# A four-layer model on eight cores: the opening reordered, and 32-row operands in its relative attention

## The chip, the cores and the metric

The kernel runs on all 8 NeuronCores of one Trainium2 chip (two dies of four cores). Each core has TensorE (PE in the profile, PEld for its weight loads), VectorE (DVE), ScalarE (ACT), GpSimd (POOL) and SyncE (SP), which run their own instruction lists and wait for each other through semaphores. DMAs are issued here from the lists of SP and ACT and move over 16 DMA engines. The metric is the device time in microseconds of the slowest core. Each core does the whole first part of the model for all 8 sequences and keeps one sequence for the rest, so no core waits for another.

## The reference, cut to what matters

Four layers follow one another, each an attention and a feed-forward part, with layer norms between them. The change is in the first part alone, attention with relative positions (8 sequences, 512 positions, 16 heads of width 8):

```
q, k, val = heads(x @ Wq + bq), heads(x @ Wk + bk), heads(x @ Wv + bv)
pos = (sinusoid(S, D) @ Wp + bp) split into heads
content_score = einsum('bhsp,bhtp->bhst', q + u, k)
pos_score     = relative_shift(einsum('bhsp,htp->bhst', q + v, pos))
out = softmax((content_score + pos_score) / sqrt(8)) @ val, then @ Wo + bo
```

## The kernel before, in words

Attention is done head by head, 8 x 16 = 128 heads, each as 4 row tiles of 128 queries against 512 keys. The 16 heads of a sequence stand in 4 groups of 4 members. One operand tile of 128 rows (`qu`, `qv`, `kk`, one per group) holds the 4 members, 32 rows each: a head of width 8 is stored in 4 pieces, since every number is split into a high and a low half-precision part (`split`, on GpSimd, L864 and L873), and 8 x 4 = 32.

A matmul over all 128 rows would sum over four heads. So one of its two operands is masked: `mask` (L880, GpSimd) copies `kk` with the rows of the other members set to zero into `own_k`, once per head, and the opening makes 16 masked position tables `pos` (L810, DVE).

Per row tile of a head the work is this. `position` (L918 and L919): two matmuls give 640 columns of position scores in `p_ps`. `keep` (L1026): ACT copies them to `pc`. After 4 row tiles `write` (L1032) stores the head to a scratch in HBM (1280 KB, ACT's DMA queue), and SP reads it back slanted by one column per row (L901, 1024 KB, `rel`): this is the relative shift. `content` (L929): one matmul into `c_ps`. `score` (L1061): DVE adds the two and takes the row minimum. `exps` (L1019): ACT. `turn` (L937): four transposes on PE, `turned` (L1068) copies them on DVE. After each 4 heads `values` (L949) multiplies by the values, in four column strips of 32.

Every engine walks the same list of steps, i = -6 to 130. In step i the positions of head i+5 are made (`AHEAD` = 5), head i+4 is written, head i+1 is scored and head i is turned. Three `rel` buffers (`RINGS`) and three `pc` buffers (`KEPT`) bound how far transfers run ahead. `attention_schedule` puts the shared jobs into steps: q, k and v projections (L958, L960, L963: PE into the one buffer `m_ps`; ACT takes q and k out at L993, GpSimd splits them; DVE takes v out at L1077), `sum` (L966) and `out` (L970). PE does a step's jobs after its row tile 2, ACT at the step's end. All nine jobs of sequence 0 stand in the first step, -6, ahead of any position matmul.

The opening is two blocks that are each ended by a barrier of all engines. In `model`, SP loads `x` (2048 KB) and five small tables, waits for them, and DVE makes `ident_b` (L2206). In `relative_attention`, SP loads eleven tables (L781); PE and DVE wait for all eleven (`loaded`), make the position table (L787 to L805) and mask it 16 times (L808, L810). Then the main block begins.

Of the kernel before, what the change touches and what calls it, by code (L numbers as in the profile page):

```python
# [15 lines left out]
P = 128  # L16
# [697 lines left out]
EXS = 3  # L714
OWNS = 3

# [33 lines left out]

def relative_attention(nc, m, tag, a, scratch):

# [4 lines left out]
    with nc.cleanup_on_exit():  # L757
# [6 lines left out]
        bqu_sum, bqv_sum = sb("bqu_sum", [P, GROUPS]), sb("bqv_sum", [P, GROUPS])  # L764
        pos = [sb(f"pos{h}", [P, S + 2], F16) for h in range(H)]
        lo_of_q, lo_of_k = marks[:, 0:1], marks[:, 1:2]
        bk = lambda j: cols[:, 3, j:j + 1]
        with nc.cleanup_on_exit():
            wp, feat = sb("wp", [P, GROUPS, P]), sb("feat", [P, S])
            full = [sb(f"pos_full{j}", [P, S]) for j in range(GROUPS)]  # L770
            high, split = ([sb(f"pos_{n}{j}", [P, S], F16) for j in range(GROUPS)] for n in ("high", "split"))
# [3 lines left out]
            consts = ((wq, "WqS"), (wk, "WkS"), (wo, "WoS"), (wv, "Wv"), (bv, "bv_rows"), (spread, "spread"),  # L775
                      (cols, "cols"), (marks, "marks"), (bo, "bo"), (wp, "WpS"), (feat, "feat"))
            with nc.Block() as block:
                @block.sync
                def _(sp):
                    for dst, src in consts:  # L780
                        sp.dma_start(dst[:], a[src]).then_inc(loaded, 16)  # L781

                @block.tensor
# [6 lines left out]
                def _(dve):  # L790
# [26 lines left out]
        own_k = [sb(f"own_k{u}", [P, S], F16) for u in range(OWNS)]  # L817
        vals = [sb(f"vals{u}", [P, TB, (H + 1) * VC]) for u in range(2)]
# [11 lines left out]
        o_ps, m_ps = ps("o", [P, S]), ps("m", [P, S])  # L830
        names = ("zeroed", "made", "used", "full_ready2", "high_ready2", "split_ready2", "vals_ready", "own_k_ready", "p_ready",
                 "pc_ready", "c_ready", "s_ready", "ex_ready", "t_ready", "et_ready", "pv_ready", "osb_ready", "ln_ready",
                 "rec_ready", "on_ready", "x_ready")
        zeroed, made, used, full_ready, high_ready, split_ready, vals_ready, own_k_ready, p_ready, \
            pc_ready, c_ready, s_ready, ex_ready, t_ready, et_ready, pv_ready, osb_ready, ln_ready, \
# [9 lines left out]
        with nc.Block() as block:  # L845
            @block.gpsimd
            def _(pool):
# [8 lines left out]
                def split(operand):  # L856

                    kind, b, j = operand
                    n = operand_at[operand]
                    dst, mark = {"qu": (qu, lo_of_q), "qv": (qv, lo_of_q), "k": (kk, lo_of_k)}[kind]  # L860
                    pool.wait_ge(full_ready, n + 1)
                    if n >= 2:
                        pool.wait_ge(split_ready, n - 1)
                    nc.gpsimd.tensor_scalar(high[n % 2][:], full[n % 2][:], mark, None, ALU.mult).then_inc(high_ready, 1)  # L864
                    pool.wait_ge(high_ready, n + 1)
                    if b >= 1:

                        g = (b - 1) * H + MEMBERS * (j + 1)
                        if kind == "k":
                            pool.wait_ge(own_k_ready, g)  # L870
                        else:
                            pool.wait_ge(c_ready if kind == "qu" else p_ready, TB * g)
                    nc.gpsimd.tensor_tensor(dst[j][:, 0:S], full[n % 2][:], high[n % 2][:], ALU.add).then_inc(split_ready, 1)  # L873

                def mask(g):
                    b, j, c = head_of(g)
                    pool.wait_ge(split_ready, operand_at["k", b, j] + 1)
                    if g >= OWNS:
                        pool.wait_ge(c_ready, TB * (g - OWNS + 1))
                    nc.gpsimd.tensor_scalar(own_k[g % OWNS][:], kk[j][:], marks[:, 2 + c:3 + c], None, ALU.mult).then_inc(own_k_ready, 1)  # L880

                for i in range(first, last + 1):
                    if i >= 0 and i + OWNS < HEADS:
                        mask(i + OWNS)
                    for job in steps.get(i, ()):
                        if job[0] == "q":
                            split(("qu", *job[1:]))
                            split(("qv", *job[1:]))
                        elif job[0] == "k":
                            split(job)  # L890
                    if i == first:
                        for g in range(OWNS):
                            mask(g)

# [15 lines left out]
            def _(pe):  # L910
                def position(g, t):
                    b, j, _ = head_of(g)
# [6 lines left out]
                    nc.tensor.matmul(p_ps[:, S:S + WIN - own], qv[j][:, t * P + 1:(t + 1) * P + 1], pos[g % H][:, 1:1 + WIN - own],  # L919
                                     start=True, stop=True).then_inc(p_ready, 1)  # L920

                def content(g, t):
                    b, j, _ = head_of(g)
                    if t == 0:
                        pe.wait_ge(split_ready, operand_at["qu", b, j] + 1)
# [27 lines left out]
                def shared(job):  # L953
# [34 lines left out]
            def _(act):  # L988
# [1194 lines left out]
def model(nc, a):  # L2183
# [9 lines left out]
    scratch = [nc.dram_tensor(f"scratch{u}", [S * WIN], F32).ap() for u in range(AHEAD)]  # L2193
    with nc.cleanup_on_exit():
        loaded = nc.alloc_semaphore("model_loaded")
        with nc.Block() as block:
            @block.sync
            def _(sp):
                for dst, name in ((m.xt, "x"), (m.ident, "ident"), (m.mean_w, "mean_w"), (m.center_w, "center_w"), (m.eps, "eps"), (m.hm, "hm")):
                    sp.dma_start(dst[:], a[name]).then_inc(loaded, 16)  # L2200
                sp.wait_ge(loaded, 6 * 16)

            @block.vector
            def _(dve):
                dve.wait_ge(loaded, 6 * 16)
                nc.vector.tensor_copy(m.ident_b[:], m.ident[:])  # L2206
# [136 lines left out]
```

## Time and profile before

| | |
|---|---|
| time, median of 3 runs | 2871.56 us (2862.41 to 2886.21) |
| the profiled execution | 2846.84 us, span 2844.8 us |
| spans of the eight cores | 2810.8 to 2844.8 us |
| PE, DVE, ACT, POOL busy | 76%, 67%, 62%, 45% of the span |
| main block of relative attention | from 38.7 us to about 1082 us |
| DMA, mean over the span | 133 GB/s; in that block about 310 GB/s |

The page is of the slowest core. Its list of slices shows the DMA engines at 90% or more from the second to the fourteenth of 40 slices, and mostly at 20% or less after that. The chain that ended last reaches back only to the last layer norm, so it says nothing about the first part; the stages there are read from windows of the span.

### The profile page before, as it was taken

The numbers are of one execution on the slowest core, as the hardware profiler recorded it, in microseconds if no ns is written. First come the engines' busy times: TensorE is split into PE (matmuls) and PEld (weight loads), VectorE is DVE, ScalarE is ACT, GpSimd is POOL, SyncE is SP. The second block draws the span as 40 slices with busy tenths as digits, with TensorE's granted clock in tenths as the row PEclk, the third lists the DMA queues.
The fourth block names the chain that finished last, engine by engine and source line by source line (L and its number), as shares of the span: only waits on it lengthen the run. The fifth ranks groups of instructions, "written<-read, shape, count | busy, mean of one in ns | idle before, by whom it ended". The sixth has DMA issues, their size and how long they took to land. (4 is left out here: it accounts for less than half of the span.)

```text
span 2844.8 us, 49660 instructions; the slowest of 8 cores (2810.8 to 2844.8 us)
## 1 busy us (share of the span) xinstructions
PE 2172.9 (76%) x17282; PEld 1261.9 (44%) x17330; DVE 1911.2 (67%) x3203; ACT 1752.4 (62%) x3536; POOL 1288.7 (45%) x837
## 2 busy tenths in 40 slices
PE   3688888788888887577777777695878888798855
PEld 1244444344444442344444444373655555465532
DVE  1377676667767674299999999324856758576641
ACT  1678777778878765466666666333756656565512
POOL 3344544445454413288888888101423425233220
PEclk7799999999999998799999999796989989899966
DMA  1899999999999980111111100202222222223100
GB/s 54 270 311 318 313 297 303 301 292 320 325 310 314 314 273 3 24 25 13 28 13 28 13 13 2 63 10 83 58 78 71 68 65 71 70 51 88 31 6 19
DMA packets 191108, 377.42 MB, mean 133 GB/s; under 512 B 19718, under 2 KB 38028, under 8 KB 188940
## 3 DMA queue, kind: packets, MB, share of 16 engines
q1 hardware_dynamic: 123276, 206.46, 26.9%
q10 hardware_dynamic: 67584, 167.78, 17.5%
q8 instruction: 140, 2.29, 0.3%
q14 instruction: 108, 0.88, 0.1%
HBM read 161.84 MB, written 168.03 MB: 116 GB/s over the span
## 5 line engine op out<-in xcount | busy, mean ns | idle before, releaser
L673 POOL TENSOR_TENSOR l1a_prob<-l1a_ex,l1a_rec 128x1024 f32<-128x1024 f32 x256 | 514.8, 2011 | 105.0 <-ACT l1a_rec L641 105.0
L1061 DVE CUSTOM_DVE_ANT_0 l0a_s<-l0a_cps_psum,l0a_rel 128x512 f32<-128x512 f32 x512 | 350.3, 684 | 293.0 <-PE l0a_cps_psum L929 184.7
L1026 ACT ACTIVATE l0a_pc<-l0a_pps_psum 128x640 f32<-128x640 f32 x512 | 358.0, 699 | 154.1 <-PE l0a_pps_psum L919 153.8
L1019 ACT ACTIVATE l0a_ex<-l0a_s,l0a_ntop 128x512 f32<-128x512 f32 x512 | 365.6, 714 | 73.6 <-DVE l0a_ntop L1061 70.8
L1068 DVE COPY l0a_et<-l0a_tps_psum 128x512 f32<-128x512 f32 x512 | 352.8, 690 | 44.2 <-PE l0a_tps_psum L937 41.8
L633 ACT ACTIVATE l1a_ex<-l1a_s_psum 128x1024 f32<-128x1024 f32 x256 | 262.2, 1025 | 194.9 <-PE l1a_s_psum L567 194.6
L604 DVE TENSOR_REDUCE l1a_top<-l1a_s_psum 128x128 bf16<-128x1024 f32 x256 | 310.9, 1215 | 26.1 <-PE l1a_s_psum L560 26.1
L937 PE MATMUL l0a_tps_psum<-model_ident,l0a_ex 128*128 128x128 f32 x2048 | 317.3, 279 | 3.7 <-DVE l0a_et L1068 3.0
L611 DVE TENSOR_REDUCE l1a_total<-l1a_ex 128x128 f32<-128x1024 f32 x256 | 309.5, 1209 | 2.4 <-ACT l1a_ex L633 2.4
L864 POOL TENSOR_SCALAR l0a_high<-l0a_x,l0a_marks 128x512 f16<-128x512 f32 x96 | 150.0, 1563 | 336.4 <-ACT l0a_x L993 336.4
L880 POOL TENSOR_SCALAR l0a_own_k<-l0a_kk,l0a_marks 128x512 f16<-128x512 f16 x128 | 199.4, 1563 | 200.9 <-PE l0a_cps_psum L929 200.9
L567 PE MATMUL l1a_s_psum<-l1a_top,l1a_minus 128*128 128x512 bf16 x512 | 156.6, 388 | 160.5 <-DVE l1a_top L604 160.5
L918 PE MATMUL l0a_pps_psum<-l0a_pos,l0a_qv 128*128 128x128 f16 (+3 forms) x512 | 162.3, 317 | 142.4 <-ACT l0a_pc L1026 125.6
L937 PEld LDWEIGHTS l0a_tps_psum<-model_ident,l0a_ex 128*128 128x128 f32 x2048 | 248.8, 144 | 47.7 <-DVE l0a_et L1068 6.6
L1930 ACT ACTIVATE l2fa_ex<-l2fa_s_psum,l2fa_ntop,l2fa_scq 128x128 f32<-128x128 f32 x384 | 170.3, 455 | 123.0 <-DVE l2fa_ntop L2018 123.0
L1964 POOL TENSOR_TENSOR l2fa_ksum<-l2fa_cos_partk,l2fa_sin_partk 128x512 f32<-128x512 f32 x48 | 65.4, 1364 | 387.9 <-DVE l2fa_sin_partk L1993 309.3
L929 PE MATMUL l0a_cps_psum<-l0a_own_k,l0a_qu 128*128 128x512 f16 x512 | 201.3, 393 | 33.1 <-DVE l0a_ntop L1061 33.0
L918 PEld LDWEIGHTS l0a_pps_psum<-l0a_pos,l0a_qv 128*128 128x128 f16 x512 | 49.9, 98 | 307.8 <-ACT l0a_pc L1026 233.7
L560 PE MATMUL l1a_s_psum<-l1a_own_q,l1a_kk 128*128 128x128 f16 x2048 | 158.2, 221 | 25.7 <-DMA l1a_own_q<-l1a_q_lo 25.5
L560 PEld LDWEIGHTS l1a_s_psum<-l1a_own_q,l1a_kk 128*128 128x128 f16 x2048 | 137.7, 99 | 87.0 <-issue 26.7
L582 PE MATMUL l1a_o_psum<-l1a_prob,l1a_own_v 128*32 128x128 f32 x4096 | 166.6, 281 | 3.2 <-POOL l1a_prob L673 3.2
L919 PE MATMUL l0a_pps_psum<-l0a_pos,l0a_qv 128*128 128x512 f16 (+3 forms) x512 | 160.8, 314 | 0.0
(340 smaller groups left out, 4213.5 us busy)
## 6 DMA issues: line engine op xcount, KB each, us to landing
scratch<-l0a_pc ACTq DMA_DIRECT2D x128, 1280.0 KB, 9.9
l0a_rel<-scratch SPq DMA_DIRECT2D x128, 1024.0 KB, 9.5
l2fa_swappedk<-l2fa_rawk SPq DMA_DIRECT2D x192, 64.0 KB, 2.0
l2fa_swappedq<-l2fa_rawq SPq DMA_DIRECT2D x192, 64.0 KB, 2.0
l2f_wqkv<-in_L_ffn_Wqkv SPq DMA_DIRECT2D x6, 1536.0 KB
l2f_vev<-l2fa_v SPq DMA_DIRECT2D x48, 128.0 KB, 2.3
l1f_w<-in_L_ffn_w SPq DMA_DIRECT2D x16, 256.0 KB, 6.0
l2f_wo<-in_L_ffn_Wo SPq DMA_DIRECT2D x6, 512.0 KB
```

Of the source, the lines that this page charges most:

```text
L560: last = nc.tensor.matmul(s_ps[n % SLOTS][:, b, :], kk[g % 2][:, ts(b * TB + k, P)], own_q[c][:, ts(b * TB + q, P)], start=(b % HALF == 0) ...
L604: nc.vector.tensor_reduce(top[n % SLOTS][:], s_ps[n % SLOTS][:].rearrange("p b q -> p q b"), AX.X, ALU.max).then_inc(top_ready, 1)
L611: nc.vector.tensor_reduce(total[n % EXS][:], ex[n % EXS][:], AX.X, ALU.add).then_inc(total_ready, 1)
L633: nc.scalar.activation(ex[n % EXS][:], s_ps[n % SLOTS][:].rearrange("p b q -> p q b"), ACT.Exp, scale=inv_scale).then_inc(ex_ready, 1)
L673: nc.gpsimd.tensor_tensor(prob[n % PROBS][:].rearrange("p b q -> p q b"), ex[n % EXS][:], rec[n % EXS][:].rearrange("p (q b) -> p q b", b= ...
L918: nc.tensor.matmul(p_ps[:, S - own:S], qv[j][:, t * P:(t + 1) * P], pos[g % H][:, 2 + S - own:2 + S], start=True, stop=True)
L929: nc.tensor.matmul(c_ps[t % 2][:], qu[j][:, ts(t, P)], own_k[g % OWNS][:], start=True, stop=True).then_inc(c_ready, 1)
L937: done = nc.tensor.transpose(t_ps[k % 2][:, ts(t, P)], ex[g % EXS][t][:, ts(k, P)], m.ident[:])
L1019: nc.scalar.activation(ex[g % EXS][t][:], s[t][:], ACT.Exp, scale=-1.0, bias=ntop[:, g % 2, t:t + 1]).then_inc(ex_ready, 1)
L1026: nc.scalar.activation(pc[g % KEPT][:, t, :], p_ps[:, first_col:first_col + WIN], ACT.Copy).then_inc(pc_ready, 1)
L1061: nc.vector.tensor_tensor_reduce(s[t][:], c_ps[t % 2][:], rel[g % RINGS][:, t, :], 1.0, 3.0e38, ALU.add, ALU.min, ntop[:, g % 2, t:t + 1]) ...
L1068: nc.vector.tensor_copy(et[g % MEMBERS][k][:], t_ps[k % 2][:]).then_inc(et_ready, 1)
```

## The change

It has two parts. In the opening, the first block is gone: its six loads are issued from ACT's queue, while SP issues first the four tables that the position table needs; PE and DVE wait for those four (`loaded`) and, at the end, for the other thirteen (`rest_loaded`). The jobs of sequence 0 are spread over steps -6 to 2. In the matmuls, `position` and `content` take the 32 rows of their own member from both operands, so that no masked copies are made: `mask`, `own_k` and the 16 masked tables go (4 position tables stay).

```diff
-    steps = {-AHEAD - 1: [("v", 0)] + [(kind, 0, j) for j in range(GROUPS) for kind in ("q", "k")]}
+    steps = {-AHEAD - 1: [("q", 0, 0), ("k", 0, 0)], -AHEAD: [("v", 0)]}
+    for j in range(1, GROUPS):
+        steps[2 * j - 2 - AHEAD + 1] = [("q", 0, j)]
+        steps[2 * j - 1 - AHEAD + 1 + (j == GROUPS - 1)] = [("k", 0, j)]
...
+            consts = ((wp, "WpS"), (feat, "feat"), (cols, "cols"), (marks, "marks"))
+            late = ((wq, "WqS"), (wk, "WkS"), (wv, "Wv"), (bv, "bv_rows"), (spread, "spread"), (bo, "bo"), (wo, "WoS"))
...
+                    for dst, src in late[:3]:
+                        sp.dma_start(dst[:], a[src]).then_inc(rest_loaded, 16)
+                @block.scalar
+                def _(act):
+                    for dst, src in shared_consts:
+                        act.dma_start(dst[:], src).then_inc(rest_loaded, 16)
+                    for dst, src in late[3:]:
+                        act.dma_start(dst[:], a[src]).then_inc(rest_loaded, 16)
...
                     for j in range(GROUPS):
+                        nc.vector.memset(pos[j][:, 0:2], 0.0)
                         dve.wait_ge(high_ready, j + 1)
-                        nc.vector.scalar_tensor_tensor(out=split[j][:], in0=high[j][:], scalar=lo_of_k, in1=full[j][:],
+                        nc.vector.scalar_tensor_tensor(out=pos[j][:, 2:], in0=high[j][:], scalar=lo_of_k, in1=full[j][:],
-                    for h in range(H):
-                        nc.vector.memset(pos[h][:, 0:2], 0.0)
-                        dve.wait_ge(split_ready, h // MEMBERS + 1)
-                        nc.vector.tensor_scalar(pos[h][:, 2:], split[h // MEMBERS][:], marks[:, 2 + h % MEMBERS:3 + h % MEMBERS],
-                                                None, ALU.mult)
                     dve.wait_ge(bias_ready, 2)
+                    dve.wait_ge(rest_loaded, REST)
+                    nc.vector.tensor_copy(m.ident_b[:], m.ident[:])
...
-                    if i >= 0 and i + OWNS < HEADS:
-                        mask(i + OWNS)
...
+                    of = slice(ROWS * c, ROWS * (c + 1))
-                    nc.tensor.matmul(p_ps[:, S - own:S], qv[j][:, t * P:(t + 1) * P], pos[g % H][:, 2 + S - own:2 + S], start=True, stop=True)
+                    nc.tensor.matmul(p_ps[:, S - own:S], qv[j][of, t * P:(t + 1) * P], pos[j][of, 2 + S - own:2 + S], start=True, stop=True)
...
-                        pe.wait_ge(own_k_ready, g + 1)
-                    nc.tensor.matmul(c_ps[t % 2][:], qu[j][:, ts(t, P)], own_k[g % OWNS][:], start=True, stop=True).then_inc(c_ready, 1)
+                    nc.tensor.matmul(c_ps[t % 2][:], qu[j][of, ts(t, P)], kk[j][of, :], start=True, stop=True).then_inc(c_ready, 1)
```

TensorE at the start of the main block, before (`m_psum` is the jobs' buffer, `pps_psum` the position scores):

```order
L963 MATMUL l0a_m_psum<-l0a_wv,model_xt 128x128 x4
L958 MATMUL l0a_m_psum<-model_xt,l0a_wq 128x512
L960 MATMUL l0a_m_psum<-model_xt,l0a_wk 128x512
L958 MATMUL l0a_m_psum<-model_xt,l0a_wq 128x512
L960 MATMUL l0a_m_psum<-model_xt,l0a_wk 128x512
L958 MATMUL l0a_m_psum<-model_xt,l0a_wq 128x512
L960 MATMUL l0a_m_psum<-model_xt,l0a_wk 128x512
L958 MATMUL l0a_m_psum<-model_xt,l0a_wq 128x512
L960 MATMUL l0a_m_psum<-model_xt,l0a_wk 128x512
L918 MATMUL l0a_pps_psum<-l0a_pos,l0a_qv 128x128
L919 MATMUL l0a_pps_psum<-l0a_pos,l0a_qv 128x512
```

The same place in the changed kernel (its L954, L956, L959, L914 and L915 are L958, L960, L963, L918 and L919 before):

```order
L954 MATMUL l0a_m_psum<-model_xt,l0a_wq 128x512
L956 MATMUL l0a_m_psum<-model_xt,l0a_wk 128x512
L914 MATMUL l0a_pps_psum<-l0a_pos,l0a_qv 128x128
L915 MATMUL l0a_pps_psum<-l0a_pos,l0a_qv 128x512
L914 MATMUL l0a_pps_psum<-l0a_pos,l0a_qv 128x256
L915 MATMUL l0a_pps_psum<-l0a_pos,l0a_qv 128x384
L914 MATMUL l0a_pps_psum<-l0a_pos,l0a_qv 128x384
L915 MATMUL l0a_pps_psum<-l0a_pos,l0a_qv 128x256
L959 MATMUL l0a_m_psum<-l0a_wv,model_xt 128x128 x4
L914 MATMUL l0a_pps_psum<-l0a_pos,l0a_qv 128x512
```

Two jobs instead of nine stand ahead of the first position matmul; v moved behind row tile 2 of head 0, and one q or k job stands at that place in each of the next four heads.

SyncE's loads before, in the second block of the opening (the first block's six stand ahead of them):

```order
L781 DMA l0a_wq<-in_L_attn_WqS 128x512
L781 DMA l0a_wk<-in_L_attn_WkS 128x512
L781 DMA l0a_wo<-in_L_attn_WoS 128x512
L781 DMA l0a_wv<-in_L_attn_Wv 128x128
L781 DMA l0a_bv<-in_L_attn_bv_rows 128x128
L781 DMA l0a_spread<-in_L_attn_spread 128x128
L781 DMA l0a_cols<-in_L_attn_cols 128x20
L781 DMA l0a_marks<-in_L_attn_marks 128x6
L781 DMA l0a_bo<-in_L_attn_bo 128x1
L781 DMA l0a_wp<-in_L_attn_WpS 128x512
L781 DMA l0a_feat<-in_L_attn_feat 128x512
```

SyncE's loads in the changed kernel, where ACT's list begins with `model_xt<-in_x` and nine more:

```order
L785 DMA l0a_wp<-in_L_attn_WpS 128x512
L785 DMA l0a_feat<-in_L_attn_feat 128x512
L785 DMA l0a_cols<-in_L_attn_cols 128x20
L785 DMA l0a_marks<-in_L_attn_marks 128x6
L787 DMA l0a_wq<-in_L_attn_WqS 128x512
L787 DMA l0a_wk<-in_L_attn_WkS 128x512
L787 DMA l0a_wv<-in_L_attn_Wv 128x128
```

The four tables that the position table needs moved from places 13, 14, 16 and 17 of SP's seventeen loads to its head.

## Rows read from the trace of the kernel before

**Rows 1.** Stages: window, length, busy time by engine (instructions), clock, DMA share, GB/s.

```profile
core 6: us, PE busy (x) PEld busy (x) DVE busy (x) ACT busy (x) POOL busy (x), PEclk, DMA share, GB/s
2.00:10.00 8.00, 0.00 (x0) 0.00 (x0) 0.00 (x0) 0.00 (x0) 0.00 (x0) 1.00 0.92 268
...
38.70:72.30 33.60, 18.49 (x25) 5.96 (x26) 0.69 (x1) 8.73 (x12) 29.03 (x29) 0.50 0.00 0
...
78.60:91.00 12.40, 5.78 (x18) 1.21 (x18) 0.00 (x0) 5.63 (x8) 3.90 (x3) 0.50 0.68 214
91.00:114.00 23.00, 15.78 (x49) 5.76 (x47) 8.15 (x23) 14.52 (x22) 3.12 (x2) 0.51 1.01 316
...
200.00:900.00 700.00, 583.70 (x3520) 300.37 (x3516) 495.18 (x1134) 542.10 (x868) 324.15 (x227) 0.97 0.98 310
```

**Rows 2.** DMA queues (packets, MB, share) and issues (count, size, us to landing), 200 to 900 us.

```profile
q10 hardware_dynamic: 48469, 120.33, 51.7%
q1 hardware_dynamic: 48243, 95.80, 46.2%
...
scratch<-l0a_pc ACTq DMA_DIRECT2D x91, 1280.0 KB, 9.8
l0a_rel<-scratch SPq DMA_DIRECT2D x92, 1024.0 KB, 9.6
```

**Rows 3.** Waits, 200 to 900 us: waiting engine and line, releaser: us, times, longest.

```profile
DVE l0a_s L1061 <- DMA l0a_rel<-scratch: 71.1, 27, 6.2
...
PEld l0a_o_psum L949 <- issue: 16.0, 90, 0.3
```

**Rows 4.** Timeline of the opening: start, duration, engine, line, operation, shapes, idle before.

```profile
0.74 0.39 SPq L2200 DMA_DIRECT2D model_xt<-in_x  x1
...
12.16 0.23 DVE L2206 CAST model_ident_b<-model_ident 128x128 bf16<-128x128 f32 x1 [12.16 <-DMA model_hm<-in_hm]
...
17.71 0.43 SPq L781 DMA_DIRECT2D l0a_feat<-in_L_attn_feat  x1
22.20 0.16 DVE L792 TENSOR_TENSOR l0a_bqu_sum<-l0a_cols 128x4 f32<-128x4 f32 x1 [9.81 <-DMA l0a_feat<-in_L_attn_feat]
...
30.85 2.73 DVE L805 SCALAR_TENSOR_TENSOR l0a_pos_split<-l0a_pos_high,l0a_marks,l0a_pos_full 128x512 f16<-128x512 f16 x4
...
37.60 0.35 DVE L810 TENSOR_SCALAR l0a_pos<-l0a_pos_split,l0a_marks 128x512 f16<-128x512 f16 x1
```

**Rows 5.** Timeline from the main block's start to the second write of the scratch.

```profile
38.70 2.05 PE L963 MATMUL l0a_m_psum<-l0a_wv,model_xt 128*128 128x128 f32 x8 [9.90 <-PEq L768]
...
40.84 1.28 ACT L1035 ACT_TABLE_LOAD   x1 [40.84 <-POOL l0a_vals L854]
...
43.78 0.69 ACT L993 ACTIVATE l0a_x<-l0a_m_psum,l0a_bqu 128x512 f32<-128x512 f32 x1 [1.65 <-PE l0a_m_psum L958]
...
48.99 1.15 POOL L873 TENSOR_TENSOR l0a_qv<-l0a_x,l0a_high 128x512 f16<-128x512 f32 x1
...
72.25 0.31 PE L918 MATMUL l0a_pps_psum<-l0a_pos,l0a_qv 128*128 128x128 f16 x1
...
78.56 0.39 ACTq L1032 DMA_DIRECT2D scratch<-l0a_pc  x1
...
84.66 0.37 ACTq L1032 DMA_DIRECT2D scratch<-l0a_pc  x1
```

**Rows 6.** Timeline of DVE: the first score of head 3.

```profile
119.50 0.69 DVE L1061 CUSTOM_DVE_ANT_0 l0a_s<-l0a_cps_psum,l0a_rel 128x512 f32<-128x512 f32 x1 [2.49 <-DMA l0a_rel<-scratch]
```

**Rows 7.** Timeline of PE in the steady stretch: values, a job, one row tile.

```profile
504.67 1.06 PE L949 MATMUL l0a_o_psum<-l0a_et,l0a_vals 128*32 128x512 f32 x8
...
974.15 1.02 PE L966 MATMUL l0a_m_psum<-l0a_osb,l0a_spread 128*128 128x512 f32 x2
975.01 0.38 PE L929 MATMUL l0a_cps_psum<-l0a_own_k,l0a_qu 128*128 128x512 f16 x1
...
975.95 0.38 PE L929 MATMUL l0a_cps_psum<-l0a_own_k,l0a_qu 128*128 128x512 f16 x1
```

More of the change, by code:

```diff
@@ L714 @@
 EXS = 3
-OWNS = 3
 LAG = 2
@@ L748, in attention_schedule, with relative_attention @@
     return steps, {job: n for n, job in enumerate(jobs)}, {operand: n for n, operand in enumerate(operands)}
-def relative_attention(nc, m, tag, a, scratch):
+def relative_attention(nc, m, tag, a, scratch, shared_consts):
     inv_scale = 1.0 / float(HD) ** 0.5
@@ L764, in relative_attention @@
         bqu_sum, bqv_sum = sb("bqu_sum", [P, GROUPS]), sb("bqv_sum", [P, GROUPS])
-        pos = [sb(f"pos{h}", [P, S + 2], F16) for h in range(H)]
+        pos = [sb(f"pos{j}", [P, S + 2], F16) for j in range(GROUPS)]
+        rest_loaded = sem("rest_loaded")
+        REST = 16 * (7 + len(shared_consts))
         lo_of_q, lo_of_k = marks[:, 0:1], marks[:, 1:2]
@@ L770, in relative_attention @@
             full = [sb(f"pos_full{j}", [P, S]) for j in range(GROUPS)]
-            high, split = ([sb(f"pos_{n}{j}", [P, S], F16) for j in range(GROUPS)] for n in ("high", "split"))
+            high = [sb(f"pos_high{j}", [P, S], F16) for j in range(GROUPS)]
             pos_ps = [ps(f"pos{j}", [P, S]) for j in range(GROUPS)]
@@ L774, in relative_attention @@
                 sem(n) for n in ("loaded", "bias_sum", "bias_ready", "pos_made", "full_ready", "high_ready", "split_ready"))
-            consts = ((wq, "WqS"), (wk, "WkS"), (wo, "WoS"), (wv, "Wv"), (bv, "bv_rows"), (spread, "spread"),
-                      (cols, "cols"), (marks, "marks"), (bo, "bo"), (wp, "WpS"), (feat, "feat"))
+            consts = ((wp, "WpS"), (feat, "feat"), (cols, "cols"), (marks, "marks"))
+            late = ((wq, "WqS"), (wk, "WkS"), (wv, "Wv"), (bv, "bv_rows"), (spread, "spread"), (bo, "bo"), (wo, "WoS"))
             with nc.Block() as block:
@@ L816, in relative_attention @@
         full, high = [sb(f"x{u}", [P, S]) for u in range(2)], [sb(f"high{u}", [P, S], F16) for u in range(2)]
-        own_k = [sb(f"own_k{u}", [P, S], F16) for u in range(OWNS)]
         vals = [sb(f"vals{u}", [P, TB, (H + 1) * VC]) for u in range(2)]
@@ L830, in relative_attention @@
         o_ps, m_ps = ps("o", [P, S]), ps("m", [P, S])
-        names = ("zeroed", "made", "used", "full_ready2", "high_ready2", "split_ready2", "vals_ready", "own_k_ready", "p_ready",
+        names = ("zeroed", "made", "used", "full_ready2", "high_ready2", "split_ready2", "vals_ready", "p_ready",
                  "pc_ready", "c_ready", "s_ready", "ex_ready", "t_ready", "et_ready", "pv_ready", "osb_ready", "ln_ready",
                  "rec_ready", "on_ready", "x_ready")
-        zeroed, made, used, full_ready, high_ready, split_ready, vals_ready, own_k_ready, p_ready, \
+        zeroed, made, used, full_ready, high_ready, split_ready, vals_ready, p_ready, \
             pc_ready, c_ready, s_ready, ex_ready, t_ready, et_ready, pv_ready, osb_ready, ln_ready, \
@@ L868, in split @@
                         g = (b - 1) * H + MEMBERS * (j + 1)
[L869 to L872, printed above, removed]
+                        pool.wait_ge(p_ready if kind == "qv" else c_ready, TB * g)
                     nc.gpsimd.tensor_tensor(dst[j][:, 0:S], full[n % 2][:], high[n % 2][:], ALU.add).then_inc(split_ready, 1)
[L875 to L880, printed above, removed]
                 for i in range(first, last + 1):
-                    if i >= 0 and i + OWNS < HEADS:
-                        mask(i + OWNS)
                     for job in steps.get(i, ()):
@@ L890, in _ @@
                             split(job)
-                    if i == first:
-                        for g in range(OWNS):
-                            mask(g)
             @block.sync
@@ L911, in position @@
                 def position(g, t):
-                    b, j, _ = head_of(g)
+                    b, j, c = head_of(g)
+                    of = slice(ROWS * c, ROWS * (c + 1))
                     if t == 0:
@@ L917, in position @@
                     own = P * (t + 1)
-                    nc.tensor.matmul(p_ps[:, S - own:S], qv[j][:, t * P:(t + 1) * P], pos[g % H][:, 2 + S - own:2 + S], start=True, stop=True)
-                    nc.tensor.matmul(p_ps[:, S:S + WIN - own], qv[j][:, t * P + 1:(t + 1) * P + 1], pos[g % H][:, 1:1 + WIN - own],
+                    nc.tensor.matmul(p_ps[:, S - own:S], qv[j][of, t * P:(t + 1) * P], pos[j][of, 2 + S - own:2 + S], start=True, stop=True)
+                    nc.tensor.matmul(p_ps[:, S:S + WIN - own], qv[j][of, t * P + 1:(t + 1) * P + 1], pos[j][of, 1:1 + WIN - own],
                                      start=True, stop=True).then_inc(p_ready, 1)
                 def content(g, t):
-                    b, j, _ = head_of(g)
+                    b, j, c = head_of(g)
+                    of = slice(ROWS * c, ROWS * (c + 1))
                     if t == 0:
-                        pe.wait_ge(split_ready, operand_at["qu", b, j] + 1)
-                        pe.wait_ge(own_k_ready, g + 1)
+                        pe.wait_ge(split_ready, max(operand_at["qu", b, j], operand_at["k", b, j]) + 1)
                     if TB * g + t >= 2:
                         pe.wait_ge(s_ready, TB * g + t - 1)
-                    nc.tensor.matmul(c_ps[t % 2][:], qu[j][:, ts(t, P)], own_k[g % OWNS][:], start=True, stop=True).then_inc(c_ready, 1)
+                    nc.tensor.matmul(c_ps[t % 2][:], qu[j][of, ts(t, P)], kk[j][of, :], start=True, stop=True).then_inc(c_ready, 1)
                 def turn(g, k):
@@ L971, in shared @@
                     done.then_inc(made, 1)
+                pe.wait_ge(rest_loaded, REST)
                 for i in range(first, last + 1):
@@ L1034, in _ @@
                 act.wait_ge(zeroed, KEPT + GROUPS + 2)
+                act.wait_ge(rest_loaded, REST)
                 nc.scalar.preload_act_table_set(LN_EXP)
@@ L2193, in model @@
     scratch = [nc.dram_tensor(f"scratch{u}", [S * WIN], F32).ap() for u in range(AHEAD)]
[L2194 to L2206, printed above, removed]
+    shared_consts = [(dst, a[name]) for dst, name in ((m.xt, "x"), (m.ident, "ident"), (m.mean_w, "mean_w"), (m.center_w, "center_w"),
+                                                      (m.eps, "eps"), (m.hm, "hm"))]
     def of(prefix):
         return {name[len(prefix):]: ap for name, ap in a.items() if name.startswith(prefix)}
-    relative_attention(nc, m, "l0a", of("L0_attn_"), scratch)
+    relative_attention(nc, m, "l0a", of("L0_attn_"), scratch, shared_consts)
     m.zt = nc.alloc_sbuf_tensor("model_zt", [P, T], F32)
```

## The prediction, made before the changed kernel ran

> **What bounds the kernel now.** I read the stages first, as windows of the span [rows 1]. In the steady part of relative attention, 200 to 900 us, the DMA engines are busy 0.98 of the time at 310 GB/s, and no compute engine is: TensorE, the busiest, has 583.7 of 700 us, and that counts overlaps. Then the issues in that stretch [rows 2]: 91 or 92 heads, so 700/91.5 = 7.65 us a head. A head moves 1280 + 1024 KB = 2.36 MB, and 2.36 MB at 310 GB/s is 7.6 us: the transfers set the pace. Both queues are served side by side (51.7% and 46.2% of the engines' time), and a transfer takes 9.6 to 9.8 us to land because others share the engines. The waits agree [rows 3]: DVE's score waits 71.1 us for `rel`.
>
> So 128 heads cost about 128 x 2.36 MB of transfer, whatever the engines do, and the end of this part is the time at which the transfers start, plus that, plus what the DMA engines idle in between. They idle before they start: from 38.7 to 72.3 us their share is 0.00 [rows 1], and the first write is issued at 78.56 us [rows 5]. After it they idle little: 0.68 busy until 91 us, which loses 12.4 x 0.32 = 4.0 us, then 1.01. All later parts of the model follow in sequence and are untouched. The question is how much earlier the first write goes out, and what is given back after it.
>
> **Part 1: the loads.** Before, the opening waits twice: the first block's loads are there at 12.16 us, the second's at 22.20 us [rows 4]. After, the table computation waits for 0.53 MB that is issued first, beside `x` (2.1 MB) on the other queue. Lower bound: nothing else moves; then the fourth load is issued at about 2.1 us (0.45 us each from 0.74) and lands 4.5 us later, as `feat` did from 17.71 to 22.20: 6.6 us. Upper bound: `x` goes first, 12.2 us as before. I take equal shares, since the two queues split the engines nearly evenly [rows 2]: 2 x 0.53 MB at 268 GB/s from 2 us, plus some 2 us until the waiter runs (data flow fades after 10 us and the waiter runs at 12.16 us): 8.3 us. Gain 22.2 - 8.3 = 13.9 us.
>
> All loads are 3.8 MB, at 268 GB/s done by about 18 us. DVE comes to the wait for them (`rest_loaded`) at 8.3 + 11.4 = 19.7 us, so it costs nothing; with 1.7 us to spare it does bind if the first tables come at the lower bound.
>
> **Part 2: the masks of the opening.** The split of the table ends at 30.85 + 2.73 = 33.58, the 16th mask at 37.95 us [rows 4]: 4.4 us that go; the cast of `ident_b` (0.23 us) comes in. Gain 4.2 us. The main block then starts 18.1 us earlier, at 20.6 instead of 38.7 us.
>
> **Part 3: the jobs.** With T the start of the main block (38.7 before), nine jobs run through one PSUM buffer and two GpSimd buffers, and the first position matmul comes at 72.25 = T + 33.6 [rows 5]. After, it needs q alone: ScalarE is ready at 40.84 + 1.28, T + 3.4, and from ScalarE's first eviction (43.78) to the end of `qv` (48.99 + 1.15) it took 6.36 us; with 0.1 us for the hand-over that is T + 9.9. Gain 23.7 us. The job k in between ends near T + 7 and hides behind GpSimd. Against this, v now stands behind row tile 2 of head 0: 2.05 us, of which about 0.8 passes while ScalarE copies the row tile anyway, so 1.25 us. At the first write: 13.9 + 4.2 + 23.7 - 1.25 = **40.5 us earlier**, at 38 us.
>
> **Part 4: given back.** The other six jobs now lie in the steps -4 to 0 and 2. Writes came 84.66 - 78.56 = 6.1 us apart; a job adds about 1.3 us on TensorE, q another 0.5 us on ScalarE. From the first write to the first score of head 3 it took 119.50 - 78.56 = 40.9 us [rows 5, 6], waits for DMA included. After, the six steps are about 7.8, 7.3, 7.8, 7.4, 9.0 (job and transposes at the low clock) and 6.1 = 45.4 us. Given back 4.5 us. Bounds: 0, if the waits for DMA shrink by as much, and 13 us, if five jobs cost their full 2.07 + 1.4 us each beyond the 4 us of DMA slack. From there transfers set the pace again, and the job in step 2 hides behind them.
>
> **Part 5: the steady part.** 128 masks leave GpSimd, and TensorE reads 32 rows instead of 128. I cost this at 0: GpSimd had 324 of 700 us of work and nothing late hung on it, and the transfers cover TensorE. If that cover went, TensorE would count: a row tile takes 975.95 - 975.01 = 0.94 us, values 1.06 us a head, jobs about 0.9 us a head (a `sum` 0.86, one in most steps) [rows 7], so 4 x 0.94 + 1.06 + 0.9 = 5.7 us of 7.65. What the trace does not show is a row strip of 32 next to full matmuls. Its nearest row is `values`, in column strips: the weight load ahead of it stands idle 16.0 us in 90 cases, 0.18 us each [rows 3]. The change passes in and out of strips once per row tile, 8 times a head. Bounds 0 and 0.18 us; at the upper end TensorE needs 7.1 us, still under 7.65. A gain is not excluded either: the last 2% of DMA idleness is worth up to 0.02 x 950 = 19 us.
>
> The Trainium skill, TensorEngine Tiling (Array Packing), section "Tiling Modes", says that a change of the tiling mode drains TensorE. That speaks against this change; the 0.18 us ahead of the column strips agrees with it, and by it the sum stays as it is unless a drain costs more than this.
>
> **Sum.** 40.5 - 4.5 = 36 us. The profiled execution took 2846.84 us (span 2844.8); it would take 2811. The median of the runs, 2871.56, lies 24.7 us above it, so 2871.6 - 36 = **2836 us**.
>
> **Rivals.**
> - *The drain takes TensorE's slack.* For: 1024 changes of mode; TensorE and ScalarE wait on each other for one `p_ps`, so each drain lengthens that loop, and after a late read the engines catch up more slowly. Against: 0.18 us leaves TensorE at 7.1 us. If the DMA share falls from 0.98 to 0.96, 2% of 950 us = 19 us is lost: 2855 us. Chance 0.18.
> - *The drain is dear and the kernel gets slower.* TensorE sets the pace once 5.7 + 8d exceeds 7.65, at d = 0.24 us; over about 123 heads the 36 us are eaten at d = 0.28. At 0.35 us a head costs 8.5 us, 123 x 0.85 = 105 us more: 2941 us. Against: twice the only row there is. Chance 0.05.
> - *The clock falls.* 32-row matmuls may keep less of the array at work. The granted clock was 0.50 at 18.49 us of TensorE work in 33.6, and 0.97 at 583.7 in 700 [rows 1]. At half the clock a head needs 11.4 us: 123 x 3.75 = 461 us more, 3297 us. Against: transposes, values and jobs are unchanged and are most of the work. Chance 0.03.
> - *The lighter engines also lift the transfers,* share 1.00: 19 us more gain, 2817 us. For: shorter GpSimd queue, one wait less ahead of `content`. Against: share 0.98 leaves little. Chance 0.12.
> - That unmasked tiles do nothing for the pace is my own forecast; that the opening does nothing is excluded by the idle DMA engines.
>
> **Chances and range.** About 1% (28.7 us, so 2842.8 us) is what this measurement can tell from no change. The forecast has 0.62; its own range, from the bounds of parts 1 and 4, is 36 + 1.7 + 4.5 = 42 down to 36 - 3.9 - 8.5 = 24 us, 2829 to 2848 us; I put 0.52 of it beyond 1%. Faster 0.52 + 0.12 = 0.64; within 1% 0.10 + 0.18 = 0.28; slower 0.05 + 0.03 = 0.08. The range takes in the first and the fourth rival with their neighbours: 2815 to 2862 us.
>
> **What would show it.** First table operation on DVE near 8.3 us; main block at 20.6; first position matmul at 30.5, first write at 38, first score of head 3 near 83 us; DMA share still 0.98 and 7.65 us a head from 200 to 900; clock 0.97; the last write some 36 us earlier. Wrong would be: idle time ahead of the transposes' weight loads that makes TensorE release the scores late, a share under 0.95, or first tables after 12 us.

## The result: slower, and the profile after

The changed kernel takes 2939.58 us (median of 4 runs, 2932.59 to 2962.61) against 2866.98 us for the kernel before in the same series: ratio 1.0234, 95% interval 1.0189 to 1.0279. The forecast was 2836 us, faster; the time is 104 us above it and outside its range. Now and then an execution of any kernel is disturbed (one die at a lower clock and some per cent longer); the ratios leave those out, the medians do not, so ratios are compared below, and where a profile has a disturbed die, the cores of the other are read.

The opening did roughly what was forecast. The timeline of the changed kernel (slowest core; start, duration, engine, line, operation, idle before) answers to [rows 4 to 6]:

```profile
0.74 0.42 ACTq L792 DMA_DIRECT2D model_xt<-in_x  x1
0.74 0.38 SPq L785 DMA_DIRECT2D l0a_wp<-in_L_attn_WpS  x1
2.12 0.55 SPq L785 DMA_DIRECT2D l0a_marks<-in_L_attn_marks  x1
14.13 0.16 DVE L805 TENSOR_TENSOR l0a_bqu_sum<-l0a_cols 128x4 f32<-128x4 f32 x1 [14.13 <-DMA l0a_marks<-in_L_attn_marks]
25.42 2.04 PE L954 MATMUL l0a_m_psum<-model_xt,l0a_wq 128*128 128x512 f32 x2 [5.70 <-PEq L772]
35.28 0.28 PE L914 MATMUL l0a_pps_psum<-l0a_pos,l0a_qv 32*128 32x128 f16 x1 [2.98 <-POOL l0a_qv L880]
42.42 0.39 ACTq L1029 DMA_DIRECT2D scratch<-l0a_pc  x1
89.17 0.68 DVE L1059 CUSTOM_DVE_ANT_0 l0a_s<-l0a_cps_psum,l0a_rel 128x512 f32<-128x512 f32 x1
```

The first write is issued at 42.42 instead of 78.56 us, 36.1 us earlier (33 on the mean of the eight cores); the first score of head 3 comes at 89.17 instead of 119.50. All of that and more is lost in the steady part. The windows of the changed kernel answer to [rows 1], with the same columns:

```profile
core 4: us, PE busy (x) PEld busy (x) DVE busy (x) ACT busy (x) POOL busy (x), PEclk, DMA share, GB/s
2.00:10.00 8.00, 0.00 (x0) 0.00 (x0) 0.00 (x0) 0.00 (x0) 0.00 (x0) 1.00 0.96 290
25.40:35.30 9.90, 4.14 (x5) 1.01 (x6) 0.00 (x0) 3.24 (x4) 7.63 (x14) 0.50 0.00 0
42.40:51.00 8.60, 5.44 (x12) 1.15 (x12) 0.00 (x0) 3.98 (x6) 0.70 (x1) 0.50 0.67 232
200.00:900.00 700.00, 669.22 (x3191) 290.26 (x3192) 453.90 (x1023) 497.39 (x786) 171.04 (x126) 0.82 0.89 280
```

GpSimd lost its masks (324 to 171 us), as planned. But TensorE went from 583.7 to 669.2 busy us, its clock from 0.97 to 0.82, and the DMA share from 0.98 to 0.89. The issues in that stretch, as in [rows 2], are 82 to 83 heads instead of 91 to 92, so 700/82.5 = 8.5 us a head instead of 7.65, although each transfer lands sooner:

```profile
scratch<-l0a_pc ACTq DMA_DIRECT2D x82, 1280.0 KB, 9.1
l0a_rel<-scratch SPq DMA_DIRECT2D x83, 1024.0 KB, 9.0
```

The waits of the same stretch (as in [rows 3]) have turned round. DVE's wait for `rel`, 71.1 us before, no longer appears; DVE and ScalarE wait for TensorE:

```profile
ACT l0a_pc L1023 <- PE l0a_pps_psum L915: 186.1, 161, 6.0
DVE l0a_s L1059 <- PE l0a_cps_psum L925: 139.4, 125, 5.5
PEld l0a_cps_psum L925 <- issue: 122.8, 248, 1.7
PEld l0a_tps_psum L933 <- issue: 90.2, 290, 0.5
```

Two explanations fit so far: the weight loads' idle time ("issue", the drain at a change of row count) or the clock. Windows of 5 us show that the clock is not at 0.82 anywhere, it swings between its two levels (1.2 and 2.4 GHz):

```profile
425.00:430.00 5.00, 5.00 (x28) 2.48 (x28) 4.02 (x12) 4.55 (x9) 0.27 (x1) 1.00 1.00 377
430.00:435.00 5.00, 4.07 (x16) 1.84 (x15) 3.18 (x7) 4.01 (x7) 0.00 (x0) 0.60 1.03 338
435.00:440.00 5.00, 5.00 (x19) 2.23 (x19) 3.69 (x8) 3.11 (x6) 0.00 (x0) 0.50 1.01 325
440.00:445.00 5.00, 5.00 (x16) 2.21 (x16) 2.19 (x6) 2.60 (x4) 0.00 (x0) 0.54 1.02 270
445.00:450.00 5.00, 4.77 (x33) 1.99 (x34) 3.68 (x9) 4.63 (x8) 3.34 (x3) 1.00 0.85 177
```

From 435 to 445 us TensorE is busy 5.00 of 5 us and runs at half clock. The timeline of PE shows what it does there:

```profile
427.98 0.66 PE L933 MATMUL l0a_tps_psum<-model_ident,l0a_ex 128*128 128x128 f32 x4
429.29 0.66 PE L933 MATMUL l0a_tps_psum<-model_ident,l0a_ex 128*128 128x128 f32 x4
...
435.64 1.12 PE L933 MATMUL l0a_tps_psum<-model_ident,l0a_ex 128*128 128x128 f32 x4
436.69 0.60 PE L925 MATMUL l0a_cps_psum<-l0a_kk,l0a_qu 32*128 32x512 f16 x1
437.09 0.31 PE L914 MATMUL l0a_pps_psum<-l0a_pos,l0a_qv 32*128 32x128 f16 x1
437.19 0.63 PE L915 MATMUL l0a_pps_psum<-l0a_pos,l0a_qv 32*128 32x512 f16 x1
437.75 1.11 PE L933 MATMUL l0a_tps_psum<-model_ident,l0a_ex 128*128 128x128 f32 x4
442.89 1.90 PE L954 MATMUL l0a_m_psum<-model_xt,l0a_wq 128*128 128x512 f32 x2
...
445.09 0.66 PE L933 MATMUL l0a_tps_psum<-model_ident,l0a_ex 128*128 128x128 f32 x4
...
446.99 1.06 PE L945 MATMUL l0a_o_psum<-l0a_et,l0a_vals 128*32 128x512 f32 x8
```

From one row tile's transposes to the next's it takes 429.29 - 427.98 = 1.31 us at full clock and 437.75 - 435.64 = 2.11 us at half. Four of the latter are 8.4 us, more than the 7.65 us that a head's transfers cost. The half-clock stretch has only row tiles. The clock is back with the q job, before `values`: from 445.09 on the transposes take 0.66 us again. The clock records show the same throughout: of the 190 times that the clock came back on the eight cores from 200 to 900 us, each was during a q, k, v, `sum` or `out` job or `values`, or at most 1.9 us after one. Over all cores, counted in such windows from 200 to 900 us, the clock falls under 0.95 some 20 times a core in the changed kernel, once in every four heads, and 21% of the windows lie at 0.55 or less; before it fell 6 times a core, with 0.6% of the windows at 0.55 or less.

Two theories, then. **C**: 32-row matmuls do not hold TensorE's clock, and the half-clock stretches set the pace. **D**: the changes between 32 and 128 rows alone (a drain each) make TensorE the bound. A third, **N**, is that the new order of the jobs slows the steady part.

For the experiments I use one number of each profile beside the ratio: the **pace**, (last - first start of the 512 copies of the transposed weights, `l0a_et`)/127.75 heads, mean of eight cores. It is 7.45 us before and 8.28 after: 0.83 x 127.75 = 106 us more, from a first copy that is 29 us earlier (80.1 against 109.1), which makes the last copy 76.5 us later (1137.2 against 1060.7). That accounts for the 73 us between the medians.

### The profile page after: what moved, and what is told of

The parts are those of the page before. It is cut to its first block and busy times, and to the rows that moved or that the text cites. A ratio compares the mean times of both kernels' runs of the same rounds, so it can differ in the third digit from the quotient of the medians.

```text
span 2932.1 us, 49402 instructions; the slowest of 8 cores (2894.3 to 2932.1 us)
## 1 busy us (share of the span) xinstructions
PE 2403.8 (82%) x17330; PEld 1290.0 (44%) x17330; DVE 1921.1 (66%) x3175; ACT 1762.8 (60%) x3536; POOL 1091.4 (37%) x709
## 5 line engine op out<-in xcount | busy, mean ns | idle before, releaser
L933 PE MATMUL l0a_tps_psum<-model_ident,l0a_ex 128*128 128x128 f32 x2048 | 410.4, 334 | 2.2 <-DVE l0a_et L1066 2.2
L933 PEld LDWEIGHTS l0a_tps_psum<-model_ident,l0a_ex 128*128 128x128 f32 x2048 | 262.5, 164 | 176.7 <-issue 139.0
L914 PE MATMUL l0a_pps_psum<-l0a_pos,l0a_qv 32*128 32x128 f16 (+3 forms) x512 | 183.3, 358 | 64.1 <-ACT l0a_pc L1023 60.9
L925 PE MATMUL l0a_cps_psum<-l0a_kk,l0a_qu 32*128 32x512 f16 x512 | 230.7, 451 | 0.0
L915 PE MATMUL l0a_pps_psum<-l0a_pos,l0a_qv 32*128 32x512 f16 (+3 forms) x512 | 178.9, 349 | 0.0
L925 PEld LDWEIGHTS l0a_cps_psum<-l0a_kk,l0a_qu 32*128 32x128 f16 x512 | 47.6, 93 | 256.9 <-issue 191.7
L945 PE MATMUL l0a_o_psum<-l0a_et,l0a_vals 128*32 128x512 f32 x1024 | 144.7, 640 | 0.0
```

What stands on the lines that cost most here:

```text
L914: nc.tensor.matmul(p_ps[:, S - own:S], qv[j][of, t * P:(t + 1) * P], pos[j][of, 2 + S - own:2 + S], start=True, stop=True)
L925: nc.tensor.matmul(c_ps[t % 2][:], qu[j][of, ts(t, P)], kk[j][of, :], start=True, stop=True).then_inc(c_ready, 1)
L933: done = nc.tensor.transpose(t_ps[k % 2][:, ts(t, P)], ex[g % EXS][t][:, ts(k, P)], m.ident[:])
```

## Experiments

**The two halves of the change, each alone.** The new opening with masked operands:

```diff
-    nc.tensor.matmul(p_ps[:, S - own:S], qv[j][of, t * P:(t + 1) * P], pos[j][of, 2 + S - own:2 + S], start=True, stop=True)
+    nc.tensor.matmul(p_ps[:, S - own:S], qv[j][:, t * P:(t + 1) * P], pos[g % H][:, 2 + S - own:2 + S], start=True, stop=True)
...
-    nc.tensor.matmul(c_ps[t % 2][:], qu[j][of, ts(t, P)], kk[j][of, :], start=True, stop=True).then_inc(c_ready, 1)
+    nc.tensor.matmul(c_ps[t % 2][:], qu[j][:, ts(t, P)], own_k[g % OWNS][:], start=True, stop=True).then_inc(c_ready, 1)
```

> The new opening alone: loads, waits and job order as changed, but operands masked as before (128 rows, masked copies on GpSimd, 16 masked tables). Theory C (the 32-row matmuls do not hold TensorE's clock, and the stretches at half clock set the pace) and theory D (the changes of tiling mode alone make TensorE the bound) both say: the first write stays some 32 us earlier than before (36.1 us in the changed kernel, less 4.4 us for the 16 masks that are back), 7.65 us a head, clock 0.97 from 200 to 900 us: about 2867 - 32 = 2835 us. Theory N (it is the new job order that slows the steady part): 8.4 us a head, about 2940 us.

Measured: 2850.07 us, ratio 0.9953 (0.9910 to 0.9996). And the 32-row operands with the opening of before (the same lines the other way round, in the kernel before):

> The 32-row operands alone, with the opening and job order of before. Theories C and D: 8.46 us a head instead of 7.65, 123 heads x 0.81 = 100 us more, less 4.4 us for the masks of the opening: about 2963 us, clock about 0.82. Theory N: 7.65 us a head, about 2862 us.

Measured: 2972.97 us, ratio 1.0306 (1.0267 to 1.0345), pace 8.25, clock 0.82 to 0.84. So the opening helps a little, and the whole loss is in the row tiles. N falls.

**The changes of row count alone.** The masked kernel with one added 32-row matmul of one column ahead of each row tile's transposes, so that it changes row count as often as the changed kernel with nearly no 32-row work; and its control, the same in 128 rows (first line the strip, second the control):

```diff
+    nc.tensor.matmul(t_ps[k % 2][:, 0:1], pos[0][0:ROWS, 2:130], pos[0][0:ROWS, 2:3], start=True, stop=True)
+    nc.tensor.matmul(t_ps[k % 2][:, 0:1], pos[0][:, 2:130], pos[0][:, 2:3], start=True, stop=True)
```

> The new opening with masked 128-row operands (as e1_opening), and ahead of the four transposes of each row tile one extra matmul of a single column in a strip of 32 rows: the same count of mode changes as in the changed kernel, with all large matmuls in 128 rows. Its result is overwritten. Theory C: the clock stays at 0.95 or more, and at full clock the mode changes fit into the slack: within 1% of e1_opening (about 2835 to 2860 us). Theory D: the mode changes cost the 0.8 us a head again, 85 to 105 us more than e1_opening, about 2930 us.

> The control of e3_strip1: the same extra one-column matmul, but in 128 rows, so without a change of mode. Both theories: e1_opening plus 0 to 10 us, about 2840 us. What e3_strip1 takes beyond it is the price of the mode changes alone.

Measured: strip 0.9967 (0.9919 to 1.0015), pace 7.73 (cores 0 to 3); control 0.9911 (0.9879 to 0.9943), pace 7.60. The windows of the strip and of the control (core 0 each):

```profile
200.00:900.00 700.00, 643.36 (x3809) 307.23 (x3808) 486.25 (x1103) 535.85 (x847) 322.05 (x225) 0.99 0.97 304
```

```profile
200.00:900.00 700.00, 597.53 (x3839) 308.00 (x3838) 489.79 (x1116) 534.67 (x857) 324.33 (x227) 0.98 0.98 305
```

The changes make TensorE 46 us busier, yet at clock 0.99. The two ratios differ by 0.0056 and their intervals overlap: the changes cost some half a per cent, or 1.4 per cent if the far ends of the intervals are compared. The loss to be explained, from 0.9953 to 1.0234, is 2.8 per cent. D falls as the main cause.

**The clock given back.** The changed kernel with an added 512-column matmul in each row tile, in 128 rows, and the same columns in 32 rows (second line):

```diff
+    nc.tensor.matmul(t_ps[k % 2][:, 0:512], pos[0][:, 2:130], pos[0][:, 2:514], start=True, stop=True)
+    nc.tensor.matmul(t_ps[k % 2][:, 0:512], pos[0][0:ROWS, 2:130], pos[0][0:ROWS, 2:514], start=True, stop=True)
```

> The changed kernel with one more matmul in each row tile: 128 rows, 512 columns, of the first position table, into the bank that the transposes then overwrite (its result is not used). It costs TensorE some 0.21 us a row tile at full clock, 0.85 us a head. C (32-row matmuls don't hold the clock): the mean granted clock of 200 to 900 us comes back from 0.82 to 0.95 or more, and the time falls below the changed kernel's 2940 in spite of the added work, to some 2855 to 2900. D (the mode changes alone make TensorE the bound, whatever the clock): 0.85 us x 123 heads = 105 us on top, some 3040. If the clock follows TensorE's busy share alone, it stays at 0.82 or falls, and the time is 3000 or more.

> The changed kernel with the same extra 512 columns in each row tile as in the run with the 128-row fill, but over 32 rows (its result is not used): as many columns and as much TensorE time, no full-array work, no added change between row counts. C (it is 32-row work that doesn't hold the clock): the clock of 200 to 900 us stays at 0.82 or falls to 0.75, and the time is 2940 plus what the columns cost, 2980 to 3100. If keeping TensorE busier, whatever the rows, had brought the clock back in the 128-row fill, it comes back here too, to 0.95 or more, and the time is 2860 to 2890.

Measured: 0.9965 (0.9915 to 1.0015) with the 128-row fill, 1.0299 (1.0278 to 1.0321) with the 32-row fill. Windows of core 0, first the 128-row, then the 32-row fill:

```profile
200.00:900.00 700.00, 664.53 (x3829) 307.89 (x3827) 494.45 (x1111) 543.78 (x852) 184.41 (x136) 0.99 0.98 305
```

```profile
200.00:900.00 700.00, 668.69 (x3419) 289.25 (x3418) 443.52 (x997) 486.33 (x764) 163.10 (x120) 0.82 0.89 272
```

This pair decides. TensorE is as busy in both (664.5 and 668.7 of 700 us) and has the same columns to do; only the rows of one matmul differ. In 128 rows the clock is 0.99 and the added work makes the changed kernel 2.6% faster (0.9965 against 1.0234); in 32 rows the clock stays at 0.82 and nothing is won (1.0299). So the busy share alone does not hold the clock. The 32-row fill came out cheaper than the 2980 us that I had put as its lower end.

**Part of the scores in 32 rows.** Of the edit above, in the changed kernel, the position lines alone (so that only the content score stays in 32 rows, 512 of 1152 score columns of a row tile), and the content line alone with its masks (only the position scores stay, 640):

> The changed kernel with the position scores in 128 rows against masked tables again, and only the content score in 32 rows: 512 of the 1152 score columns of a row tile are left in 32 rows, with the same number of changes between row counts (two a row tile). C: the clock of 200 to 900 us lies between that of the new opening with masked operands (0.96 to 0.98) and that of the change (0.82), and the time between 2850 and 2940, nearer 2850. D: as many mode changes, so the time of the change, 2940, whatever the clock.

> The complement of the run with only the content score in 32 rows: the changed kernel with the content score in 128 rows against masked copies, and the position scores in 32 rows (640 of the 1152 score columns of a row tile instead of 512). C: the clock lies between 0.82 and 0.98; if the two forms behave alike, 0.95 or more and 2850 to 2870; if this share of 32-row work is already too large, 0.82 to 0.9 and 2900 to 2940.

Measured: content alone 0.9933 (0.9881 to 0.9985), clock 0.97 to 0.98, pace 7.71; positions alone 1.0002 (0.9961 to 1.0044), clock 0.95 to 0.98 and pace 7.70 on cores 0 to 3. Each half alone keeps the clock, and with it a pace near that of the masked kernel (7.60); the two together lose both. D had wanted 2940 us for the content alone, as it changes row count just as often.

**Without the transfers.** The changed kernel and the masked one with no write to the scratch and no read from it; `rel` is zero, so the shifted position scores are left out:

```diff
+                    nc.gpsimd.memset(rel[u][:], 0.0).then_inc(zeroed, 1)
...
-                    sp.dma_start(rel[g % RINGS][:], slanted[g % AHEAD]).then_inc(rel_ready[g % RINGS], 16)
...
-                        if t == 0 and 0 <= i + AHEAD - 1 < HEADS:
-                            write(i + AHEAD - 1)
```

> The changed kernel without the write of the position scores to the scratch and the read of the slanted ones (the shifted position scores are left out: the buffer is zero). If TensorE at the lower clock sets the pace, the relative-attention part keeps 8.0 to 8.5 us a head and the program 2880 to 2950 us. If the transfers set it still, it falls to 7 us a head or less, some 2750 or below.

> The new opening with masked 128-row operands, likewise without write and read of the scratch. If the transfers bound that form, as the kernel before, TensorE's work of some 5.8 us a head is next: 5.8 to 6.5 us a head and 2610 to 2700 us. If something else than the transfers bounds it, 7.4 us a head or more and 2800 or more.

Measured: 2927.84 and 2760.22 us. The 32-row form, core 0, window and DVE's copies (count, shortest/median/longest ns, first to last start):

```profile
200.00:900.00 700.00, 669.60 (x3194) 287.56 (x3193) 454.55 (x1024) 497.83 (x787) 171.33 (x126) 0.81 0.00 1
...
L1048 DVE COPY l0a_et<-l0a_tps_psum x512: 681/692/694, 84.5 to 1148.2; 128x512 f32<-128x512 f32 x171
```

The masked form:

```profile
200.00:900.00 700.00, 609.32 (x3778) 315.60 (x3770) 539.25 (x1217) 582.79 (x936) 351.93 (x245) 1.00 0.00 1
...
L1070 DVE COPY l0a_et<-l0a_tps_psum x512: 681/692/694, 87.1 to 975.8; 128x512 f32<-128x512 f32 x171
```

With the transfers gone the changed kernel is as slow as with them: pace 8.21 (8.28 with them), the same 669 busy us, the clock still falling some 20 times a core. TensorE at its lower clock sets the pace, and nothing else is needed to explain it. The masked kernel speeds up to 6.96 us a head, and its clock does not fall once from 200 to 900 us. That missed both ranges that I gave: the transfers did bound it, but what comes next is 7.0 us, not 5.8 to 6.5. In the timeline ScalarE, with TensorE at full clock, takes one copy and one exponential per row tile, back to back.

```profile
410.01 0.70 ACT L1031 ACTIVATE l0a_pc<-l0a_pps_psum 128x640 f32<-128x640 f32 x1
410.61 0.71 ACT L1026 ACTIVATE l0a_ex<-l0a_s,l0a_ntop 128x512 f32<-128x512 f32 x1
411.25 0.70 ACT L1031 ACTIVATE l0a_pc<-l0a_pps_psum 128x640 f32<-128x640 f32 x1
```

That is 411.25 - 410.01 = 1.24 us a row tile, 4.96 us for four; the other 2.0 us of the head lie where a job or `values` stands between row tiles. In the 32-row form at full clock the transposes also come 1.24 us apart: there ScalarE's alternation hides the drains, and unmasked tiles are neither faster nor slower.

**The tables ahead of the rest.** The new opening with masked operands, and both queues wait for the four tables before they issue the other loads:

```diff
+    sp.wait_ge(loaded, 16 * len(consts))
     for dst, src in late[:3]:
...
+    act.wait_ge(loaded, 16 * len(consts))
     for dst, src in shared_consts:
```

> The new opening with masked 128-row operands, and the queues of SP and ACT wait for the four tables before they issue the other loads. If the tables came late (14.1 us, against 8.3 forecast) because they share the engines with the 2 MB and more behind them, they land at 6 to 8.5 us now, and the first write 6 to 8 us earlier than without the wait (46.8 to 47.5); 5 to 8 us of time, some 2843. If they came late for another reason (their own issue, a fixed delay), they stay at 12 to 14 us and the time at 2850 or above.

Timeline of core 0:

```profile
2.11 0.43 SPq L786 DMA_DIRECT2D l0a_marks<-in_L_attn_marks  x1
5.79 0.33 SPq L789 DMA_DIRECT2D l0a_wq<-in_L_attn_WqS  x1
5.79 0.40 ACTq L795 DMA_DIRECT2D model_xt<-in_x  x1
5.80 0.16 DVE L808 TENSOR_TENSOR l0a_bqu_sum<-l0a_cols 128x4 f32<-128x4 f32 x1 [5.80 <-DMA l0a_marks<-in_L_attn_marks]
...
22.23 2.05 PE L978 MATMUL l0a_m_psum<-model_xt,l0a_wq 128*128 128x512 f32 x2 [10.34 <-PEq L773]
...
38.83 0.39 ACTq L1053 DMA_DIRECT2D scratch<-l0a_pc  x1
```

The tables are there at 5.80 us (14.65 without the two waits) and the first write at 38.83 (46.82). Measured: 2841.86 us, ratio 0.9897 (0.9868 to 0.9927). This is faster than both kernels: 1.0% under the one before, 3.3% under the changed one (0.9897/1.0234). Against the new opening without the waits (0.9953) the step is as expected in size, but the intervals overlap.

## Why the prediction was wrong

**Part 5 failed.** It costed the 32-row operands at 0, on the reason that TensorE has 5.7 us of work in the transfers' 7.65. The 5.7 us were added up from rows at full clock (the mean of that stretch was 0.97) and carried over to a kernel in which that clock does not hold. The steady part costs 8.28 instead of 7.45 us a head on the cores' mean, 106 us, where the forecast had 0.

**The rival that was right had 0.03.** "The clock falls" named the mechanism. Two things went wrong with it. Its reason against, that "transposes, values and jobs are unchanged and are most of the work", was answered by time at work, and the two fills show that TensorE's busy time does not decide: equal busy time, 0.99 against 0.82. And its price was all or nothing, half clock throughout for 3297 us, which made it look absurd. The clock falls once in four heads instead; a mean of 0.82 is half clock for (1 - 0.82)/0.5 = 0.36 of the time. The clock of the kernel before falls too, some 6 times a core from 200 to 900 us, and is back within 1.6 windows of 5 us on the mean; in the changed kernel it stays down for 3.3. The question to ask was whether the row tiles alone bring the clock back up. Masked ones can: 4 of 49 returns in the kernel before and 12 of 73 in the masked kernel with the new opening came among row tiles, 7.5 us or more after the last job or `values`. With 32 rows none of the 190 did.

On this the Trainium skill, TensorE: Matmul & The Clock Gate, Part 1, says that the gate sets the clock by how busy TensorE has been recently. Read as the profile's busy time, this trace disagrees: 0.50 at 5.00 of 5 us from 435 to 440. The measurement decides.

**The dear-drain rival** gave 2941 us, almost the measured number, but by chance: the one-column strips bring the same changes at a ratio of 0.9967. The waits themselves are there: after the change the transposes' weight loads stand idle for 90.2/290 = 0.31 us each, more than the 0.18 us that I had as upper bound from the column strips. At full clock they mostly hide in ScalarE's 1.24 us a row tile. The Trainium skill, TensorEngine Tiling (Array Packing), "Tiling Modes", says that a change of tiling mode drains TensorE; these waits agree.

**TensorE's and ScalarE's slack was mis-sized.** The row tile of 0.94 us [rows 7] was one pair of rows; without transfers a row tile takes 1.24 us and a head 6.96 us, so the kernel before had some 0.5 us a head to spare (7.45 - 6.96), not 1.95. After each half-clock stretch the engines catch up only slowly, and with four slow row tiles at 8.4 us there was nothing to hide them.

**Part 1 was mis-sized.** The tables came at 14.13 us, not 8.3, later even than the upper bound of 12.2. The step that failed is "equal shares" (the terms given there add to 8.1, not 8.3, which changes little). The DMA queues of the changed kernel, 2 to 10 us (packets, MB, share; q10 is ACT's, q1 SP's):

```profile
q10 hardware_dynamic: 126, 2.06, 81.0%
q1 hardware_dynamic: 139, 0.25, 15.0%
```

The engines did about as many packets of one queue as of the other, but those of `x` hold 2.06 MB/126 = 16 KB and those of the tables 0.25 MB/139 = 1.8 KB. So SP's queue had a ninth of the bytes, not half. In [rows 2] the counts are equal as well (48469 and 48243), and there the packets of both queues are of nearly one size (2.5 and 2.0 KB), which made equal packets look like equal bytes. Alone the tables land at 5.80 us, under the lower bound of 6.6.

**Part 2** was near (14.13 to 25.42 is 11.3 us; the forecast, 8.3 to 20.6, 12.3). **Part 3** was right in its chain: first position matmul 9.9 us after the main block's start, as forecast; v cost 0.8 us instead of 1.25 (first write 7.14 us after it, 6.31 before). The first write came 36.1 us earlier instead of 40.5. **Part 4**: 46.8 us from the first write to the first score of head 3, forecast 45.4. But the opening alone brings only some 13 us in the time (0.9953), of 30 us that its first write is earlier on the mean of the cores. In the profiles its first copies are 28 us ahead (80.9 against 109.1), its last 9 us (1051.7 against 1060.7), at a pace of 7.60 against 7.45. The masked row tiles are the same, the DMA share is 0.97 to 1.00, so the transfers carry a little less per second; why is open, and one profile each on different chips cannot tell a 2% difference of pace from a difference of chips.

Open too is how the gate decides: the runs show which kernels hold the clock and which do not, and what sets off the fall once in four heads was not tried. A wait of TensorE is not enough: without the transfers its waits in the masked kernel reach 1.18 us, 200 of them over 1 us on the eight cores, and the clock never falls; in the 32-row kernel none is over 0.93 us, and it falls 183 times. The masked kernel's falls go with its transfers (some 9 a core with them, none without).

## What to carry to other kernels

Here, taking rows out of matmuls that were not the bound lowered TensorE's clock, and a clock at half took away the slack that made the edit look free. Price such a risk from the row tile's duration at half clock times the stretches that have neither a job nor `values`, not from half clock throughout. Before costing an engine's edit at nothing, take away the bound (here, the transfers) and see what the next one is: 7.0, not 5.7 us. Being first on their queue did not bring the wanted loads early, since another queue moved 16 KB packets beside theirs of some 2 KB; issuing the rest after they had landed did.

## What the hardware showed unexpectedly

- TensorE, busy 5.00 of 5 us, ran at granted clock 0.50 in the changed kernel; the clock fell some 20 times a core in 700 us, without any transfer too (mean 0.81 with the DMA engines at 0.00).
- 512 columns more per row tile, in 128 rows, shortened the time by 2.6%; in 32 rows they did not.
- 0.53 MB issued first on one queue, beside 2 MB and more on the other, landed at 14.13 us; with nothing beside them at 5.80 us. From 2 to 10 us the two queues had about equal numbers of packets (139 and 126) but 0.25 and 2.06 MB.
